# A four-stage kernel on eight cores: new instruction orders, and two matmuls on zeros moved from score tiles 20 and 31 to 17 and 19

## The diff under test

The call lists of GpSimd, ScalarE, VectorE and TensorE are reordered, with the same work in them apart from the engine that runs a few small copies and splits: `hi(0, 1)`, `hi(1, 1)`, `hi(2, 1)`, `hi(3, 0)`, `lo(3, 0)`, `hi(3, 1)`, `copy_max(3, 1, 0)`, `copy_ctx(1)`, `copy_power(4)`, `copy_t(2, 1)`, `copy_t(2, 3)`, `copy_input(0)` and `copy_input(1)` are dealt out anew between the engines. `spectral(5)` moves from ahead of tile 18 to behind tile 21, `power(0)` from the end of the attention into it. The matmuls on zeros move from tiles 20 and 31 to 17 and 19. The diff, cut to the constants and to the attention's part of the lists of ScalarE and TensorE:

```diff
--- before.py
+++ after.py
@@ -77,7 +77,7 @@
 SELECTED_ROWS = P
 
 WARM_START, WARM_FOLD = 6, 1
-WARM_TILES = (20, 31)
+WARM_TILES = (17, 19)
 
 
 SECOND_BANK = ((0, 1), (2, 0))
@@ -85,7 +85,7 @@
 
 MISC = [("max_t", 0, 0), ("max_t", 0, 1), ("max_t", 1, 0), ("spectral", 6), ("max_t", 1, 1), ("spectral", 7),
         ("max_t", 2, 0), ("spectral", 8), ("max_t", 2, 1), ("max_t", 3, 0), ("products", 0), ("ctx_t", 0),
-        ("max_t", 3, 1), ("ctx_t", 1), ("ctx_t", 2), ("power", 0), ("power", 1), ("power", 2), ("power", 3),
+        ("power", 0), ("max_t", 3, 1), ("ctx_t", 1), ("ctx_t", 2), ("power", 1), ("power", 2), ("power", 3),
         ("power", 4), ("power", 5), ("power", 6), ("power", 7)]
 
 
@@ -643,18 +643,18 @@
-            copy_v(); place(0, 2); copy_w1(); place(1, 2); place(0, 3); copy_max(0, 0, 0); copy_max(0, 0, 1);
-            place(1, 3); copy_spectral(2); copy_m2(); bounce(0, 1); exp(0); copy_m4(); copy_spectral(3);
-            exp(1); copy_spectral(4); exp(2); exp(3); copy_spectral(5); exp(4); exp(5); bounce(1, 0);
-            copy_spectral(6); exp(6); exp(7); exp(8); bounce(1, 1); exp(9); exp(10); exp(11); exp(12);
-            exp(13); bounce(2, 0); exp(14); exp(15); copy_spectral(8); exp(16); exp(17); copy_ctx(0);
...
+            copy_v(); place(0, 2); copy_w1(); place(1, 2); copy_max(0, 0, 0); copy_max(0, 0, 1); place(0, 3);
+            place(1, 3); copy_m2(); copy_spectral(2); bounce(0, 1); exp(0); copy_m4(); copy_spectral(3);
+            exp(1); exp(2); copy_spectral(4); exp(3); exp(4); exp(5); bounce(1, 0); copy_spectral(5); exp(6);
+            exp(7); exp(8); copy_spectral(6); exp(9); bounce(1, 1); exp(10); exp(11); exp(12); bounce(2, 0);
+            exp(13); exp(14); exp(15); exp(16); copy_spectral(8); exp(17); bounce(2, 1); copy_ctx(0);
...
@@ -1291,34 +1291,34 @@
-            s1(0); s1(1); mask1(0); mask1(1); s1(2); mask1(2); select1(0, 2); select1(1, 2); s1(3); s1(4);
-            mask1(3); mask1(4); s1(5); fold_w1(); mask1(5); s1(6); mask1(6); select1(0, 3); s1(7); s1(8);
-            mask1(7); mask1(8); spectral(1); s1(9); s1(10); mask1(9); mask1(10); max_t(0, 0); select1(1, 3);
-            spectral(2); s1(11); mask1(11); s1(12); s1(13); mask1(12); mask1(13); s2(0); max_t(0, 1);
-            spectral(3); s1(14); mask1(14); s1(15); s2(1); s2(2); s1(16); mask1(15); spectral(4); mask1(16);
-            s1(17); mask1(17); s2(3); spectral(5); s1(18); s1(19); s2(4); s2(5); mask1(18); max_t(1, 0);
-            mask1(19); s1(20); mask1(20); s2(6); s2(7); s2(8); s1(21); s1(22); mask1(21); spectral(6);
-            mask1(22); s1(23); mask1(23); pv(0, 0); max_t(1, 1); s2(9); s1(24); mask1(24); s1(25); s2(10);
-            s2(11); s1(26); mask1(25); mask1(26); pv(0, 1); pv(0, 3); spectral(7); s1(27); s2(12); mask1(27);
-            s2(13); s1(28); mask1(28); max_t(2, 0); s2(14); s1(29); mask1(29); s2(15); s1(30); s2(16);
-            mask1(30); s1(31); spectral(8); s1(32); s2(17); mask1(31); mask1(32); pv(0, 2); s1(33); s2(18);
-            s1(34); mask1(33); s2(19); max_t(2, 1); s2(20); s1(35); mask1(34); mask1(35); pv(1, 0); s2(21);
-            s2(22); s1(36); s1(37); mask1(36); s2(23); s1(38); mask1(37); pv(1, 1); max_t(3, 0); s1(39);
-            mask1(38); s2(24); s2(25); mask1(39); s2(26); products(); pv(1, 3); s2(27); s2(28); ctx_t(0);
-            pv(1, 2); s2(29); s2(30); s2(31); pv(2, 0); max_t(3, 1); pv(2, 1); s2(32); s2(33); pv(2, 3);
-            ctx_t(1); s2(34); s2(35); pv(2, 2); s2(36); s2(37); residual(0, 1); pv(3, 0); s2(38); s2(39);
-            pv(3, 1); ctx_t(2); pv(3, 3); pv(3, 2); power(0); last_ctx_t(0); last_ctx_t(1); residual(0, 0);
-            ctx_back(0); residual(0, 2); branch(0, 0); ctx_back(1); branch(0, 1); residual(0, 3); power(1);
-            branch(0, 2); branch(0, 3); transpose(0, 0); power(2); transpose(0, 1); hidden(0); hidden(1);
-            transpose(0, 2); power(3); low(0); hidden(2); transpose(0, 3); low(1); branch(1, 0); hidden(3);
...
+            s1(0); s1(1); mask1(0); s1(2); mask1(1); mask1(2); select1(0, 2); fold_w1(); s1(3); s1(4);
+            mask1(3); mask1(4); select1(1, 2); s1(5); s1(6); mask1(5); mask1(6); spectral(1); s1(7); s1(8);
+            mask1(7); mask1(8); max_t(0, 0); select1(0, 3); select1(1, 3); s1(9); s1(10); mask1(9); mask1(10);
+            spectral(2); s1(11); s1(12); s1(13); s2(0); mask1(11); mask1(12); mask1(13); max_t(0, 1);
+            spectral(3); s1(14); s1(15); mask1(14); mask1(15); s1(16); s2(1); s2(2); s2(3); mask1(16);
+            spectral(4); s1(17); s1(18); mask1(17); s2(4); s2(5); mask1(18); max_t(1, 0); s1(19); mask1(19);
+            s2(6); s2(7); s1(20); s1(21); mask1(20); s2(8); mask1(21); spectral(5); s1(22); s1(23);
+            mask1(22); mask1(23); pv(0, 0); spectral(6); s1(24); s2(9); mask1(24); s1(25); max_t(1, 1);
+            mask1(25); s1(26); s2(10); s2(11); mask1(26); s1(27); s2(12); mask1(27); spectral(7); pv(0, 1);
+            s2(13); s1(28); s1(29); mask1(28); max_t(2, 0); pv(0, 3); mask1(29); s2(14); s1(30); s2(15);
+            s2(16); s1(31); mask1(30); mask1(31); spectral(8); s2(17); s1(32); mask1(32); pv(0, 2);
+            max_t(2, 1); s1(33); s2(18); mask1(33); s1(34); s2(19); s2(20); s1(35); mask1(34); mask1(35);
+            pv(1, 0); s1(36); s2(21); mask1(36); s1(37); s2(22); s1(38); s2(23); pv(1, 1); max_t(3, 0);
+            mask1(37); s2(24); s2(25); mask1(38); s1(39); s2(26); mask1(39); products(); pv(1, 3); s2(27);
+            s2(28); ctx_t(0); pv(1, 2); s2(29); s2(30); s2(31); power(0); pv(2, 0); max_t(3, 1); s2(32);
+            s2(33); pv(2, 1); pv(2, 3); s2(34); s2(35); s2(36); ctx_t(1); pv(2, 2); s2(37); s2(38); s2(39);
+            pv(3, 0); ctx_t(2); pv(3, 1); pv(3, 3); pv(3, 2); power(1); last_ctx_t(0); residual(0, 0);
+            residual(0, 2); residual(0, 1); ctx_back(0); last_ctx_t(1); branch(0, 0); branch(0, 1);
+            residual(0, 3); ctx_back(1); power(2); branch(0, 2); transpose(0, 0); branch(0, 3); transpose(0, 1);
+            hidden(0); hidden(1); transpose(0, 2); power(3); low(0); hidden(2); transpose(0, 3); low(1);
...
```

More of the change, by code:

```diff
@@ L522, in root @@
                                         ALU.pow)._wait_ge(s_norm[stage][i], VARIANCE).then_inc(s_norm[stage][i], 1)
[L523 to L530, removed]
+            hi(0, 0); lo(0, 0); hi(0, 1); lo(0, 1); gains(); dequant(4); dequant(0); hi(1, 0); lo(1, 0);
+            mask(0, 0); hi(1, 1); even_products(); odd_products(); lo(1, 1); mask(0, 1); roots(); pick_roots();
+            mask(0, 3); hi(2, 0); lo(2, 0); sigma(0); sigma(1); mask(0, 2); sigma(2); dequant(3); hi(2, 1);
+            lo(2, 1); scale_w(0); mask(1, 0); scale_w(1); mask(1, 1); scale_w(2); dequant(2); hi(3, 0);
+            scale_w(3); scale_w(4); mask(1, 3); dequant(1); mask(1, 2); mask(2, 0); dequant(8); mask(2, 1);
+            mask(2, 3); mask(2, 2); root(0, 0); root(0, 1); bias(0); root(0, 2); root(0, 3); bias(1); dequant(5);
+            dequant(6); bias(2); bias(3); root(1, 0); root(1, 1); root(1, 2); root(1, 3); root(2, 0); root(2, 1);
+            dequant(7); root(2, 2); root(2, 3); root(3, 0); root(3, 1); root(3, 2); root(3, 3)
         @block.scalar
@@ L655, in _ @@
-            gelu(2); copy_low(1); gelu(3); copy_low(2); copy_low(3); copy_t(1, 1); copy_power(4);
-            copy_power(5); copy_t(1, 2); copy_input(1); copy_power(6); copy_power(7); silu_table();
-            copy_t(2, 0); copy_t(2, 1); silu(0); silu(1); copy_t(2, 2); silu(2); silu(3)
+            copy_v(); place(0, 2); copy_w1(); place(1, 2); copy_max(0, 0, 0); copy_max(0, 0, 1); place(0, 3);
+            place(1, 3); copy_m2(); copy_spectral(2); bounce(0, 1); exp(0); copy_m4(); copy_spectral(3);
@@ new lines, in _ @@
+            exp(1); exp(2); copy_spectral(4); exp(3); exp(4); exp(5); bounce(1, 0); copy_spectral(5); exp(6);
+            exp(7); exp(8); copy_spectral(6); exp(9); bounce(1, 1); exp(10); exp(11); exp(12); bounce(2, 0);
+            exp(13); exp(14); exp(15); exp(16); copy_spectral(8); exp(17); bounce(2, 1); copy_ctx(0);
+            exp(18); exp(19); exp(20); exp(21); exp(22); exp(23); bounce(3, 0); exp(24); exp(25); exp(26);
+            exp(27); exp(28); exp(29); copy_power(0); exp(30); exp(31); copy_max(3, 1, 0); exp(32); exp(33);
@@ L659, in _ @@
+            exp(34); exp(35); exp(36); exp(37); exp(38); exp(39); copy_power(1); gelu_table();
+            copy_ctx_back(1); copy_power(2); copy_t(0, 0); gelu(0); gelu(1); copy_low(0); copy_low(1);
+            gelu(2); gelu(3); copy_low(2); copy_t(1, 1); copy_low(3); copy_input(0); copy_power(5);
+            copy_power(6); copy_t(1, 2); silu_table(); copy_power(7); copy_t(2, 0); silu(0); silu(1);
+            copy_t(2, 2); copy_t(2, 3); silu(2); silu(3)
         @block.vector
@@ L828, in product @@
                 v.tensor_tensor(hid2[:, i, :, :], up, sil[:, i, :, :], ALU.mult)._wait_ge(s_up, i + 1).then_inc(s_hid2, 1)
[L829 to L847, removed]
@@ L848, in _ @@
```

(44 more changed lines are left out.)

## The program it belongs to

```python
# x: (8, 512, 128), one sequence for each core
def _L0_attn_ref(x, W_DKV, W_UK, W_UV, W_UQ, W_O):      # 16 heads of 8, latent of 32
    c_kv = x @ W_DKV
    k, v, q = c_kv @ W_UK, c_kv @ W_UV, x @ W_UQ
    scores = where(causal, q @ k.T / sqrt(8), -inf)
    return (softmax(scores) @ v) @ W_O
def _L0_ffn_ref(x, U1, V1, b1, U2, V2, b2):
    return gelu(x @ U1 @ V1 + b1) @ U2 @ V2 + b2
def _spectral_normalize(W):                             # W_A, W_B, W_C, 128 x 128
    for _ in range(10):
        v = W.T @ u; v = v / (norm(v) + 1e-12)
        u = W @ v;   u = u / (norm(u) + 1e-12)
    v = W.T @ u; v = v / (norm(v) + 1e-12)
    return W / (u @ (W @ v))
def _L1_attn_ref(x, W_A, W_B, W_C):
    h[t] = h[t - 1] @ A.T + x[t] @ B.T
    return h @ C.T
def _L1_ffn_ref(x, w_gate, w_up, w_down):               # integers times 1/127
    return (silu(x @ wg.T) * (x @ wu.T)) @ wd.T
x = layernorm(x + attn0(x)); x = layernorm(x + ffn0(x))
x = layernorm(x + attn1(x)); x = layernorm(x + ffn1(x))
```

## The kernel as it stood

| what | value |
| --- | --- |
| time, median of 3 runs | 101.37 us (101.31 to 101.48) |
| the profiled execution's own time | 101.08 us |
| its span on the slowest core, core 2 | 99.4 us |
| spans of the other seven cores | 94.0 to 94.8 us |
| TensorE busy, share of the span | 91.8 us, 92% |
| VectorE, ScalarE, GpSimd busy | 65.3, 50.0, 39.2 us |
| share of TensorE in the chain that ended last | 82% |

### One profiled run, no edit

The page is one execution under the profiler, slowest core; times in us unless marked ns, Lnnn a source line. Parts: engine busy times, 40 slices in busy tenths (PEclk is TensorE's granted clock), DMA queues, the critical chain, the costliest instruction groups (busy, mean ns, idle before and its releaser), DMA issues.

```text
span 99.4 us, 2308 instructions; the slowest of 8 cores (94.0 to 99.4 us)
## 1 busy us (share of the span) xinstructions
PE 91.8 (92%) x760; PEld 58.6 (59%) x761; DVE 65.3 (66%) x189; ACT 50.0 (50%) x116; POOL 39.2 (39%) x90
## 2 busy tenths in 40 slices
PE   4999899999999999999999999899999997999950
PEld 1536343788736155434624436888858685999940
DVE  3868799967955667899633407673568468387471
ACT  3137645285651575787884852649653306221300
POOL 6402991000130926699670000179088004042230
PEclk9999999999955559999999999999999999999998
DMA  0450574070000000000120000000000000000011
GB/s 2 150 191 0 123 122 74 1 225 19 1 0 8 3 2 3 2 7 2 29 79 7 0 0 0 0 7 0 0 0 0 3 7 0 0 0 0 7 53 53
DMA packets 2787, 2.93 MB, mean 29 GB/s; under 512 B 728, under 2 KB 2232, under 8 KB 2776
## 3 DMA queue, kind: packets, MB, share of 16 engines
q1 hardware_dynamic: 2344, 2.12, 8.6%
q0 software_dynamic: 288, 0.40, 1.7%
q10 hardware_dynamic: 144, 0.26, 0.7%
HBM read 1.71 MB, written 0.26 MB: 20 GB/s over the span
## 4 chain that ended last, share of the span: by engine, by line
PE 82%; DVE 7%; ACT 3%; issue 3%; POOL 2%; POOLq 1%
PE bank_ctx L1070 11%; PE bank_s L1263 5%; PE bank_s L1228 4%; PE bank_s L1025 3%; PE bank_misc L858 3%; PE bank_s L1004 3%; PE bank_s L1043 3%; PE bank_ctx L947 3%; PE bank_s L1284 3%; PE bank_s L866 3%; PE bank_s L1006 2%; PE bank_s L1177 2%; PE bank_s L1045 2%; PE bank_misc L1096 2%; POOL rstd L521 2%
## 5 line engine op out<-in xcount | busy, mean ns | idle before, releaser
L596 ACT ACTIVATE probs<-bank_s 128x512 f32<-128x512 f32 x40 | 21.6, 593 | 6.6 <-PE bank_s L1057 2.7
L521 POOL TENSOR_TENSOR rstd<-mv,minus_half 128x1 f32<-128x1 f32 x16 | 8.7, 553 | 31.3 <-DVE mv L786 31.2
L711 DVE TENSOR_REDUCE row_max<-bank_s 128x1 f32<-128x512 f32 x16 | 10.7, 685 | 3.1 <-PE bank_s L1026 2.9
L1070 PE MATMUL bank_ctx<-probs,v_aug 128*9 128x512 f32 (+3 forms) x128 | 12.5, 477 | 0.2 <-ACT ctx_sb L537 0.2
L713 DVE TENSOR_REDUCE row_max<-bank_s 128x4 f32<-128x512 f32 x16 | 10.6, 686 | 1.2 <-PE bank_s L1026 1.2
L1025 PE MATMUL bank_s<-causal_x,ident_x 64*128 64x256 bf16 (+1 forms) x40 | 9.4, 278 | 0.0
L506 POOL TENSOR_SCALAR_AFFINE_SELECT probs<-probs 128x512 f32<-128x512 f32 x12 | 7.5, 632 | 2.9 <-ACT probs L596 2.9
L1026 PE MATMUL bank_s<-causal_x,ident_x 64*128 64x128 bf16 (+1 forms) x40 | 7.7, 223 | 0.0
L715 DVE TENSOR_REDUCE row_max<-bank_s 128x2 f32<-128x512 f32 x8 | 5.4, 688 | 2.6 <-PE bank_s L1026 2.6
L1263 PE MATMUL bank_s<-h_sb,pw 128*128 128x128 f32 x30 | 6.5, 309 | 0.6 <-DVE h_sb L823 0.5
L823 DVE TENSOR_TENSOR h_sb<-bank_s,h_sb 128x128 f32<-128x128 f32 x15 | 4.4, 291 | 3.4 <-PE bank_s L1263 2.8
(11 more groups left out here) (222 smaller groups left out, 221.4 us busy)
## 6 DMA issues: line engine op xcount, KB each, us to landing
wi<-wi_in SPq DMA_DIRECT2D x1, 576.0 KB, 5.8
wabc<-wabc_in SPq DMA_DIRECT2D x1, 384.0 KB, 2.9
qk<-parts SPq DMA_DIRECT2D x6, 64.0 KB
qk<-parts POOLq DMA_DIRECT2D x6, 64.0 KB, 4.0
xT<-xT_in ACTq DMA_DIRECT2D x1, 256.0 KB, 3.0
out<-xn SPq DMA_DIRECT2D x4, 64.0 KB, 1.6
qk<-max_rows SPq DMA_DIRECT2D x12, 2.0 KB
w<-w_in SPq DMA_DIRECT2D x1, 80.0 KB, 2.8
```

The lines of the kernel that those rows point to most:

```text
L521: nc.gpsimd.tensor_tensor(rstd[:, stage, i:i + 1], mv[:, stage, i, 1:2], minus_half[:, :], ALU.pow)._wait_ge(s_norm[stage][i], VARIANCE).t ...
L596: nc.scalar.activation(prob_tile(n, kind, pp, u), bank_s2[:, k % 3, :], ACT.Exp, scale=SCALE)._wait_ge(s_s2, k + 1).then_inc(s_exp, 1)
L711: best = v.tensor_reduce(row_max[:, n, FIRST_MAX + 3, pp, u:u + 1], scores, AX_X, ALU.max)
L1070: last = mm(bank_ctx[32 * h:32 * h + HD + 1, j * P:SEQ], v_aug[:, j, HPQ * n + h, :], prob_block(n, j, h), start=(j == 0), stop=(j == KEY_ ...
```

## On the chip

Run time went down by 4.8%.

| | before | after |
| --- | --- | --- |
| time, median of 4 executions | 101.41 us (101.31 to 101.48) | 96.31 us (96.17 to 97.24) |
| ratio, 95% interval | | 0.9518 (0.9474 to 0.9562) |
| span of the slowest core, profiled execution | 99.4 us | 94.6 us |
| lowest mean granted clock of any core in it | 0.945 | 0.999 |
| TensorE busy, ScalarE busy on that core | 91.8, 50.0 us | 87.5, 49.7 us |

What follows compares the result with a forecast made beforehand. The prediction took TensorE as the bound where the change acts, with one slowed core setting the time; 101.37 less 4.6 gave 96.8 us if no core falls, with a range of 96.0 to 101.6 us.

Steps and rivals of the forecast that it cites:

- One core's granted clock sets the time: Core 2 spans 99.4 us at mean clock 0.945, core 0 94.8 us at 1.000; the 4.6 us difference should go.
- The price of the fall: About ten microseconds at half speed after 27 us on core 2, put at 4.6 us.
- The zeros' number stays two, so they cost nothing net: Matmuls on zeros on TensorE move to tiles 17 and 19; still two of them, so no net cost.
- the reshuffled orders bring nothing of their own: Shuffling the later stages, with otherwise the same work, was given no gain, give or take half a microsecond.
- The crowd of spectral(2) to (5) stands ahead of the fall, and the change thins it: Spectral(5), 0.83 us on TensorE, moves from close behind spectral(2) to (4) to behind four more score tiles; part of 4.6 us.
- The zeros at 17 and 19 stand before the time of the fall: Tile 20's zeros came at 29.03 us, after the fall; the new places precede it; part of the 4.6 us.
- two of the parts: Moving spectral(5) out of the crowd and the zeros to tiles 17 and 19, together credited with the 4.6 us.
- a third, which it had counted as nothing: The other new orders, holding the same work, given no gain, give or take half a microsecond.
- The rival, falls at other places: A core falls at tile 31 or spectral(4): 4.6 us stay, worse tail makes 101.8 us; slower by over 0.2%: chance 0.17.

## Afterwards

### Why the prediction was right, and which steps of it were wrong

**One core's granted clock sets the time: right, and it is the main cause.** The prediction read the 4.6 us between the slowest core, 99.4 us at a mean clock of 0.945, and an undisturbed core, 94.8 us at 1.000, as the price of some ten microseconds at half speed, and took it off. After the change no core of the profiled execution is below 0.999, and the slowest spans 94.6 us. The strongest evidence is the old kernel itself: in 26 of 27 further executions one to six cores fell (a mean granted clock below 0.97) and the time was 100.92 to 101.59 us; in the one where none fell it took 96.27 us, as the new kernel does (96.31 us). The gain of 5.1 us is the fall of the clock that no longer comes; it was forecast as 4.6 us, to 96.8 us.

**The price of the fall: a little too small.** The 4.6 us were read from an execution of 101.08 us and taken off a median of 101.37 us; within that one execution the sum is 96.5 us. Over the 27 executions the slowest core spans 99.8 us in the median and the slowest undisturbed core 94.8 us, so the fall costs 5.0 us of the time.

**The zeros' number stays two, so they cost nothing net: mis-sized on the core.** From the key product to the last normalisation of the last stage an undisturbed core takes 85.86 us before and 85.26 us after. With the new orders and the zeros at tiles 20 and 31 it takes 85.88 us, with no zeros 85.10 us. Two matmuls on zeros thus cost 0.78 us at the old place and 0.16 us at the new one, and the missed term is 0.6 us. That the reshuffled orders bring nothing of their own was right in this stretch: 0.02 us. Little of the 0.6 us reaches the time of the chip. In the profiled executions the key product starts on the latest core at 6.79 us before and at 7.05 us after, and the old kernel without a fall took 96.27 us, no longer than the new one.

**The crowd of spectral(2) to (5) stands ahead of the fall, and the change thins it: half of the cause.** Spectral(2) to (5) are groups of float32 products of one to four columns, which stood close together before the fall. Putting spectral(5) back near spectral(4) in the new kernel brought falls to 16 of 40 cores and 100.42 us. The edit also brought a wait of 0.2 us, but four of the eight traced cores had that wait and no fall, so the place of spectral(5) is the likelier cause. Moving it in the old orders made things worse: 103.27 us with the zeros at 20 and 31, and 32 of 48 cores fallen. There TensorE waits 0.4 us for a row maximum in the time that spectral(5) had filled. That this idle time is what makes more cores fall is not shown, as three of the eight traced cores had it and did not fall.

**The zeros at 17 and 19 stand before the time of the fall: wrong as a cause by itself.** With the zeros alone moved, the kernel took 101.22 us, ratio 0.9992 (0.9966 to 1.0018), and 66 of 88 cores fell, where 70 of 216 had. In the new orders the zeros are needed, as far as four executions tell: without any the median was 101.02 us. The tiles 17 and 19 are not: with zeros at 20 and 31 none of 32 cores had the long fall, and the time was 97.34 us.

**The parts act together.** Orders without zeros 101.02 us, zeros without orders 101.22 us, spectral(5) and zeros without the other orders 100.25 us, all together 96.31 us. The prediction had put the whole effect on two of the parts; that a third, which it had counted as nothing, came with the same diff was luck. What else in the new orders is needed stays open. One difference is that pv(0, 1) and pv(0, 3), two groups of float32 products with nine output rows each, stand side by side in the old orders and apart in the new ones. It can't be what starts the falls of the old orders with spectral(5) and the zeros moved: there the falls of the two traced cores that fell begin at 30.8 and 30.2 us, and the two groups come at 35.7 us on both. Whether it lengthens them was not tried.

**The rival, falls at other places, was real.** With the zeros at 20 and 31 it came at 4 of 32 cores, near 23.5 us on the three that were traced, and in the whole change at 1 of 32, by its mean clock. It costs about 1.3 us on the core that has it, 87.23 us against 85.84 to 86.08 us from the key product to the last normalisation. The long fall did not come back at tile 31, which had lost its zeros.

The Trainium skill, in TensorE: Matmul & The Clock Gate, section "What's actually happening", says that the monitor that sets this clock runs freely and is not reset when a kernel starts. The runs agree with it: the kernel before fell on none to six of eight cores in one execution, and on other cores in the next. In the section "Why this matters for your kernels" of the same title the Trainium skill ties drops in mid-kernel to idle gaps between bursts of matmuls. Here the measurement differs: from 26 to 27 us, just ahead of its fall, core 2 of the kernel before had TensorE busy for 1.00 of 1.00 us at a granted clock of 1.00, with small float32 products in it.

### What to carry to other kernels

Look at the granted clock of every core before reading anything else of a kernel on many cores: where each core falls with a chance of one in three, as here (70 of 216), the slowest of eight falls nearly always, and a steady time such as 101.3 to 101.5 us hides that it is a matter of chance for the single core. A change against such falls is to be judged by how many cores fall over several executions, and together with the rest of the order, since parts that look like the cure (zeros earlier, a sparse product moved) made more cores fall when made alone: 66 of 88 and 32 of 48. A matmul on zeros does not cost the same everywhere: two of them cost 0.78 us at tiles 20 and 31 and 0.16 us at tiles 17 and 19 of the same order. Why the second place is cheaper the runs do not show, so try more than one place and measure each on a core at full clock.

### What the runs showed of the hardware that was not expected

- TensorE can be granted half speed while the profile has it busy all the time: on core 2 of the kernel before it is busy for every microsecond from 18 us on up to the fall at 27 us, and from 28 to 30 us for 2.00 of 2.00 us at 0.50. The busy time of the profile does not tell whether the clock will hold.
- The length of the falls differs with the order of the work: about 3 us with the new orders and zeros at 20 and 31, about 7 or 10 us with the zeros alone moved, about 10 us before, and about 14 us with spectral(5) moved in the old orders, zeros at 20 and 31 (core 0 at 0.93 from 26 to 28 us, then 0.50 from 28 us on, span 101.5 us). By mean clock of a core that is 0.976, 0.964 or 0.947, 0.946 and 0.933.
- A core can fall twice, as core 0 of the new orders without zeros did at 23.4 and 30.2 us.
